# Weight sums in whole tiles, shared out anew over the stages, and rotation angles behind the first token tiles

**Profiler page.** The page is one execution under the profiler, slowest core; times in us unless marked ns, Lnnn a source line. Parts: engine busy times, 40 slices in busy tenths (PEclk is TensorE's granted clock), DMA queues, the critical chain, the costliest instruction groups (busy, mean ns, idle before and its releaser), DMA issues. The chain is left out here.

```text
span 2615.7 us, 32778 instructions; the slowest of 8 cores (2581.8 to 2615.7 us)
## 1 busy us (share of the span) xinstructions
PE 2043.5 (78%) x11820; PEld 1113.5 (43%) x11820; DVE 1407.8 (54%) x1584; ACT 891.4 (34%) x1343; POOL 214.0 (8%) x336
## 2 busy tenths in 40 slices
PE   0226564677767677579999999999999777799997
PEld 0124332565656562234444444444444323344443
DVE  3566186343434332317666767676767477745453
ACT  1247366565656542222333333323211144100000
POOL 0000000000000000000111011101000022211010
PEclk9967876898989898889999999999999899899998
DMA  5875686888787759948888888888654389766652
GB/s 154 265 233 174 128 201 167 186 178 178 173 175 171 175 127 293 279 182 290 290 297 293 284 294 289 296 292 297 224 192 169 119 307 330 265 202 205 217 174 79
DMA packets 113633, 578.24 MB, mean 221 GB/s; under 512 B 13378, under 2 KB 13634, under 8 KB 73154
## 3 DMA queue, kind: packets, MB, share of 16 engines
q0 software_dynamic: 45616, 231.76, 32.4%
q1 hardware_dynamic: 48274, 273.09, 31.8%
q10 hardware_dynamic: 19584, 71.31, 9.3%
HBM read 581.35 MB, written 50.33 MB: 241 GB/s over the span
## 5 line engine op out<-in xcount | busy, mean ns | idle before, releaser
L1318 PE MATMUL pg<-k1r,wgut 128*128 128x512 bf16 x2048 | 452.7, 379 | 0.0
L1318 PE MATMUL pu<-k1r,wgut 128*128 128x512 bf16 x2048 | 452.5, 379 | 0.0
L908 PE MATMUL pw<-wob,wg_b 128*128 128x256 bf16 x2048 | 273.7, 292 | 140.2 <-ACT wcb L1017 95.2
L1495 PE MATMUL pd<-k,wdt 128*128 128x512 bf16 x1536 | 336.2, 382 | 13.9 <-DVE hq L1569 8.1
L1318 PEld LDWEIGHTS pu<-k1r,wgut 128*128 128x128 bf16 x2048 | 200.5, 98 | 241.5
L1318 PEld LDWEIGHTS pg<-k1r,wgut 128*128 128x128 bf16 x2048 | 200.4, 98 | 241.6 <-issue 0.3
L908 PEld LDWEIGHTS pw<-wob,wg_b 128*128 128x128 bf16 x2048 | 205.0, 104 | 190.0 <-issue 156.3
L1334 ACT ACTIVATE gst<-hst 128x1024 f32<-128x1024 f32 x64 | 67.6, 1057 | 577.8 <-DVE hst L1390 577.8
L1495 PEld LDWEIGHTS pd<-k,wdt 128*128 128x128 bf16 x1536 | 151.1, 98 | 199.1 <-issue 20.9
L205 DVE TENSOR_REDUCE ppcol<-ppv 128x1 f32<-128x1024 f32 x128 | 151.9, 1213 | 130.4 <-DMA ppv<-wgu 130.2
L220 ACT ACTIVATE pp_dump<-ppa 128x1024 bf16<-128x1024 f32 x128 | 135.5, 1058 | 147.0 <-DMA ppa<-wgu 141.8
(11 more groups left out here) (205 smaller groups left out, 2176.8 us busy)
## 6 DMA issues: line engine op xcount, KB each, us to landing
wguf<-wgu SPq DMA_DIRECT2D x128, 1024.0 KB, 7.4
ppa<-wgu ACTq DMA_DIRECT2D x128, 512.0 KB, 7.6
ppv<-wgu SPq DMA_DIRECT2D x128, 512.0 KB, 8.8
wds<-wd POOLq DMA_DIRECT2D x64, 1024.0 KB, 9.4
wdf<-wd SPq DMA_DIRECT2D x64, 1024.0 KB, 8.8
wob<-wo POOLq DMA_DIRECT2D x32, 1024.0 KB, 11.9
h_spill<-hst POOLq DMA_DIRECT2D x64, 512.0 KB, 4.7
hq<-h_spill POOLq DMA_DIRECT2D x64, 512.0 KB, 6.7
```

Source lines behind the costliest of these rows:

```text
L908: mm = t.matmul(pw[:, 0:256], wg_b[ft][:, 128 * i:128 * (i + 1)], wo_b[un % 2][:, 256 * i:256 * (i + 1)], start=i == 0, stop=i == 15)
L1318: mm = t.matmul(heads(bank[:, 512 * th:512 * (th + 1)], 4), wgu_t[k % NWT][:, 128 * c:128 * (c + 1)], k1r4[:, 4 * th:4 * (th + 1), c, :], ...
L1495: mm = t.matmul(pd[cc % 4][:, 512 * th:512 * (th + 1)], wd_t[k % NDT][:, 128 * fl:128 * (fl + 1)], k2[f][:, 512 * th:512 * (th + 1)], star ...
```

**Starting point.**

| what | value |
|---|---|
| time, median of 3 runs | 2608.08 us (2607.03 to 2615.2) |
| the profiled execution's own time | 2617.25 us |
| its span on the slowest core (core 7) | 2615.7 us; cores 2581.8 to 2615.7 us |
| busy share of the span | PE 78%, PEld 43%, DVE 54%, ACT 34% |
| DMA | 578.24 MB, mean 221 GB/s |
| a sum of a half tile, DVE, line 205 | 1213 ns, 128 times |
| a sum of a half tile, ACT, line 220 | 1058 ns and 187 ns to read the sum, 128 times |
| DVE idle before line 205, for its loads | 130.2 us |
| ACT idle before line 220, for its loads | 141.8 us |
| PE idle in the output stage, for line 1224 | 58.0 us |

**Computes.**

```python
# per batch row; t = 2048 tokens, C = 2048, F = 8192
def _layernorm(x, axis=-1, eps=1e-5): ...
def _quant_weight(w):
    scale = jnp.clip(jnp.mean(jnp.abs(w)), EPS, None)
    wq = jnp.clip(jnp.round(w / scale), -1.0, 1.0) * scale
    return w + jax.lax.stop_gradient(wq - w)
def _quant_act(x):
    scale = 127.0 / jnp.clip(jnp.max(jnp.abs(x), axis=-1, keepdims=True), EPS, None)
    xq = jnp.clip(jnp.round(x * scale), -128.0, 127.0) / scale
    return x + jax.lax.stop_gradient(xq - x)
def bitlinear(x, w):
    return jnp.einsum('btc,oc->bto', _quant_act(x), _quant_weight(w))
...
xn = _layernorm(x, axis=-1)
# attention: 16 heads of 128, partial rotation of q and k by cos, sin of pos * inv,
# a window of 512 with a sink, plus attention to 128 compressed blocks;
# then two weight products, Wg by group and Wo
attn = _L0_attn_ref(xn, ...)
# feed-forward: h = bitlinear(xn, w_gate_up); a, b = split(h)
#               ffn = bitlinear(silu(a) * b, w_down)
x = x + attn + _L0_ffn_ref(xn, w_gate_up, w_down)
```

**Patch.** VectorE's sums take whole tiles of 128 x 2048 (two buffers in place of three of half the size): 32, 8, 32 and 16 tiles in the four stages. ScalarE's loads are whole tiles into one buffer, summed as two halves in place: 32, 8, 32 and 8 halves. In half tiles the stages have 96, 24, 96 and 40. The angle inputs, the angles and the sink terms are moved behind the first token tiles, and the identity has a semaphore of its own.

```diff
--- before.py
+++ after.py
@@ -120,9 +120,10 @@
 I16 = mybir.dt.int16
 NVA = 129
 
-PPV = [0, 32, 44, 92, 128]
-PPA = [0, 24, 44, 92, 128]
-NPV, NPA = 3, 2
+
+PPV = [0, 32, 40, 72, 88]
+PPA = [0, 32, 40, 72, 80]
+NPV = 2
 NSUM = PPV[-1] + PPA[-1]
 
 
@@ -186,19 +187,16 @@
 
     ppes = es.enter_context(ExitStack())
     s_plv = [sem(f"s_plv{i}") for i in range(NPV)]
-    s_pla = [sem(f"s_pla{i}") for i in range(NPA)]
+    s_pla = sem("s_pla")
     s_ppv, s_ppa = sem("s_ppv"), sem("s_ppa")
-    pp_v = [_sb(ppes, nc, f"ppv{i}", [128, 1024]) for i in range(NPV)]
-    pp_a = [_sb(ppes, nc, f"ppa{i}", [128, 1024]) for i in range(NPA)]
-    pp_dump = _sb(ppes, nc, "pp_dump", [128, 1024], BF16)
-
-    def half_tile(k):
-        return dram["wgu"][128 * (k // 2):128 * (k // 2 + 1), 1024 * (k % 2):1024 * (k % 2 + 1)]
+    pp_v = [_sb(ppes, nc, f"ppv{i}", [128, 2048]) for i in range(NPV)]
+    pp_a = _sb(ppes, nc, "ppa", [128, 2048])
 
     def pp_load_v(s, n):
         if n >= NPV:
             s.wait_ge(s_ppv, n - NPV + 1)
-        s.dma_start(out=pp_v[n % NPV][:], in_=half_tile(n)).then_inc(s_plv[n % NPV], 16)
+        s.dma_start(out=pp_v[n % NPV][:], in_=dram["wgu"][128 * n:128 * (n + 1), :]
+                    ).then_inc(s_plv[n % NPV], 16)
 
     def pp_sum_v(v, n):
         v.wait_ge(s_plv[n % NPV], 16 * (n // NPV + 1))
@@ -206,26 +204,24 @@
                      apply_absolute_value=True).then_inc(s_ppv, 1)
 
     def pp_load_a(a, n):
-        if n >= NPA:
-            a.wait_ge(s_ppa, n - NPA + 1)
-        a.dma_start(out=pp_a[n % NPA][:], in_=half_tile(PPV[-1] + n)
-                    ).then_inc(s_pla[n % NPA], 16)
-
-    def pp_sum_a(a, n):
-
-        a.wait_ge(s_pla[n % NPA], 16 * (n // NPA + 1))
         if n:
-            a.wait_ge(s_ppa, n)
+            a.wait_ge(s_ppa, 2 * n)
         k = PPV[-1] + n
-        a.activation(pp_dump[:], pp_a[n % NPA][:], AF.Abs,
-                     accum_out=ppcol[:, k:k + 1]).then_inc(s_ppa, 1)
-        if n + NPA < PPA[-1]:
-            pp_load_a(a, n + NPA)
-
-
-    s_aux, s_iota = sem("s_aux"), sem("s_iota")
+        a.dma_start(out=pp_a[:], in_=dram["wgu"][128 * k:128 * (k + 1), :]).then_inc(s_pla, 16)
+
+    def pp_sum_a(a, m):
+
+        half = pp_a[:, 1024 * (m % 2):1024 * (m % 2 + 1)]
+        a.wait_ge(s_pla, 16 * (m // 2 + 1))
+        k = PPV[-1] + m
+        a.activation(half, half, AF.Abs, accum_out=ppcol[:, k:k + 1]).then_inc(s_ppa, 1)
+        if m % 2 and m + 1 < PPA[-1]:
+            pp_load_a(a, m // 2 + 1)
+
+
+    s_idn, s_aux, s_iota = sem("s_idn"), sem("s_aux"), sem("s_iota")
     s_cv, s_ca, s_ct = sem("s_cv"), sem("s_ca"), sem("s_ct")
-    NAUX = 9
+    NAUX = 7
     LTH = float(np.log(THETA) / 32.0)
 
     k_bf = _sb(kvl, nc, "k_bf", [128, KVN], BF16)
@@ -281,11 +277,12 @@
     with nc.Block() as block:
         @block.sync
         def _(s):
-            for dst, name in ((identb, "ident"), (identf, "identf"), (tri, "tri"),
-                              (kvalid, "kvalid"), (qnw, "qnw"), (knw, "knw"),
-                              (sinkr, "sink"), (pos, "pos")):
+            s.dma_start(out=identb[:], in_=dram["ident"]).then_inc(s_idn, 16)
+            pp_load_v(s, 0)
+            for dst, name in ((pos, "pos"), (kvalid, "kvalid"), (qnw, "qnw"), (knw, "knw"),
+                              (sinkr, "sink"), (identf, "identf"), (tri, "tri")):
                 s.dma_start(out=dst[:], in_=dram[name]).then_inc(s_aux, 16)
-            for n in range(PPV[0], PPV[1]):
+            for n in range(1, PPV[1]):
                 pp_load_v(s, n)
 
         @block.gpsimd
@@ -298,10 +295,11 @@
                 if i == 1:
                     g.iota(iot[:], [[1, 32]], base=0, channel_multiplier=0,
                            allow_small_or_imprecise_dtypes=True).then_inc(s_iota, 1)
+                if i == 2:
                     g.dma_start(out=wkv[:], in_=dram["wkv"]).then_inc(s_wkv, 16)
-                if i == 7:
+                if i == 6:
                     g.dma_start(out=wqc[:], in_=dram["wqc"]).then_inc(s_wqc, 16)
-                if i == 13:
+                if i == 12:
                     g.dma_start(out=wcp0[:], in_=dram["wcomp"][:, 0:4096]
                                 ).then_inc(s_wcp[0], 16)
 
@@ -360,12 +358,14 @@
                                   start=c == 0, stop=c == NCH - 1)
                 mm.then_inc(s_qcm, 1)
 
-            t.wait_ge(s_cv, 1)
-            t.wait_ge(s_aux, 128)
-            t.matmul(pc0[:, 0:H], onesq[0:1, :], sinkr[:], start=True,
-                     stop=True).then_inc(s_ct, 1)
+            t.wait_ge(s_idn, 16)
             for i in range(NVT):
                 turn_x(i)
+                if i == 2:
+                    t.wait_ge(s_cv, 1)
+                    t.wait_ge(s_aux, 16 * NAUX)
+                    t.matmul(pc0[:, 0:H], onesq[0:1, :], sinkr[:], start=True,
+                             stop=True).then_inc(s_ct, 1)
                 if i > NOT:
                     turn_k1(i - NOT - 1)
                 if i >= 5:
@@ -417,18 +417,10 @@
                              bias=epsln[:, 0:1]).then_inc(s_std, 1)
 
             pp_load_a(a, 0)
-            pp_load_a(a, 1)
             tiles = list(range(PPA[0], PPA[1]))
             a.wait_ge(s_iota, 1)
             a.activation(inv[:], iot[:], AF.Exp, scale=-LTH).then_inc(s_ca, 1)
-            a.wait_ge(s_ct, 1)
-            a.copy(sinkrep[:], pc0[:, 0:H]).then_inc(s_ca, 1)
-            a.wait_ge(s_ca, 2)
-            a.activation(esink[:], sinkrep[:], AF.Exp).then_inc(s_ca, 1)
-            a.wait_ge(s_cv, 14)
-            a.activation(sink_[:], ang2, AF.Sin, scale=TWO_PI).then_inc(s_ca, 1)
-            a.wait_ge(s_cv, 22)
-            a.activation(cosk[:], ang2, AF.Sin, scale=TWO_PI).then_inc(s_ca, 1)
+            a.wait_ge(s_cv, 2)
             deviation(0)
             for i in range(NVT):
                 j = i - NOT
@@ -453,8 +445,19 @@
                     out_kv((i - 7) // 2)
                 if i >= 14:
                     out_qc(i - 14)
-                for n in range(2 if j < 0 else 1):
+                for n in range(2):
                     pp_sum_a(a, tiles.pop(0))
+                if i == 3:
+                    a.wait_ge(s_ct, 1)
+                    a.copy(sinkrep[:], pc0[:, 0:H]).then_inc(s_ca, 1)
+                    a.wait_ge(s_ca, 2)
+                    a.activation(esink[:], sinkrep[:], AF.Exp).then_inc(s_ca, 1)
+                if i == 4:
+                    a.wait_ge(s_cv, 14)
+                    a.activation(sink_[:], ang2, AF.Sin, scale=TWO_PI).then_inc(s_ca, 1)
+                if i == 6:
+                    a.wait_ge(s_cv, 22)
+                    a.activation(cosk[:], ang2, AF.Sin, scale=TWO_PI).then_inc(s_ca, 1)
             out_xn(NVT - 1)
             out_k1(QT - 1)
             spill_k1(QT - 2)
@@ -516,15 +519,18 @@
             ch.inc(v.memset(onesq[:], 1.0))
             ch.inc(v.memset(epsln[:], LN_EPS))
             ch.inc(v.memset(ppcol[:], 0.0))
-            v.wait_ge(s_aux, 128)
-            ch.inc(v.tensor_scalar(kqw[:], knw[:], qnw[:, 0:1], SCALE, ALU.mult, ALU.mult))
-            v.wait_ge(s_ca, 1)
-            ch.inc(v.tensor_tensor(heads(ang, NKV),
-                                   pos[:].unsqueeze(2).broadcast_to([128, NKV, 32]),
-                                   inv[:].unsqueeze(1).broadcast_to([128, NKV, 32]),
-                                   op=ALU.mult))
-            ch.inc(v.memset(angw, 0.0))
-            for shift in range(2):
+            def angle_inputs():
+                v.wait_ge(s_aux, 16 * NAUX)
+                ch.inc(v.tensor_scalar(kqw[:], knw[:], qnw[:, 0:1], SCALE, ALU.mult, ALU.mult))
+                v.wait_ge(s_ca, 1)
+                ch.inc(v.tensor_tensor(heads(ang, NKV),
+                                       pos[:].unsqueeze(2).broadcast_to([128, NKV, 32]),
+                                       inv[:].unsqueeze(1).broadcast_to([128, NKV, 32]),
+                                       op=ALU.mult))
+                ch.inc(v.memset(angw, 0.0))
+                v.tensor_copy(v3[:, :, 128:129], kvalid[:].unsqueeze(2))
+
+            def angles(shift):
                 v.wait_ge(s_cv, ch.n)
                 if shift:
                     v.wait_ge(s_ca, 4)
@@ -544,14 +550,18 @@
                 ch.inc(v.tensor_scalar(angw, ang2, -1.0, 0.5, ALU.mult, ALU.is_gt))
                 v.wait_ge(s_cv, ch.n)
                 ch.inc(v.tensor_tensor(ang2, ang2, angw, op=ALU.add))
-            v.tensor_copy(v3[:, :, 128:129], kvalid[:].unsqueeze(2))
+
             stats(0)
             for i in range(NVT):
                 if i + 1 < NVT:
                     stats(i + 1)
                 normalise(i)
-                for n in range(3 if i < NOT else 1):
+                for n in range(2):
                     pp_sum_v(v, tiles.pop(0))
+                if i == 1:
+                    angle_inputs()
+                if i in (2, 4):
+                    angles(i // 2 - 1)
     ps1.close()
     ph1.close()
```

(12 more changed lines are left out.)

**Outcome.** New time over old: 0.9587, so faster.

The changed kernel takes 2505.39 us (median of 4 runs, 2501.37 to 2511.86) beside 2611.43 us for the kernel before in the same comparison: a ratio of 0.9587, 95% interval 0.9551 to 0.9624. That is 106 us off, where 50 were forecast, and it lies under the range given.

The account below looks back on a forecast made before the run. The prediction took transfers to bound the output stage before, TensorE after, and transfers to pace the first stage. Output -74, first +34, attention -8 and query -2 gave -50 us: 2558 us, range 2530 to 2592.

Parts of the forecast that it names:

- 74 us off the output stage: Output stage: with 32 of 72 half tiles taken out, TensorE sets the stage again, 512 matmuls needing 108 us; 74 us off.
- 34 us more in the first: First stage: 20 MB more to transfer puts the last normalisation near 275 us; the stage ends some 34 us later.
- 8 off the attention stage: Attention stage: one of three ScalarE sums per head goes, 16 times 1.24 us, half where TensorE waits for evictions; 8 us off.
- 2 off the query stage: Query stage: 8 half tiles of transfers fewer, but VectorE (DVE) gains 4 us of sums; 2 us off.
- The mean rate assumed up to the last normalisation: First stage: DMA at 280 GB/s, a little under the best slice (289), so 73 MB take 261 us.
- late loads that convert to bf16: First stage: the late casting loads, which moved less, shift the last normalisation from 261 to near 275 us.
- The bytes: First stage: about 52 MB move today up to the last normalisation; 20 MB more were to make 73 MB.
- the tail behind the last normalisation: First stage: about 40 us of matmuls follow the last token tile's normalisation today.
- The early start: First stage: with angles and small loads no longer ahead, the first tile is normalised near 11 us instead of 42.6.
- The reason given for the old length: Output stage before: it waits for transfers, later slices managing 48 matmuls in 20 us with the DMA 0.92 to 0.98 busy.
- The strongest way to the other side: First stage at only 202 GB/s: 73 MB take 360 us, cost over 120 us, time about 2640 us; slower overall given 0.08.

**Why the prediction had the direction right and half the size of the result.**

The forecast was a sum over four stages: 74 us off the output stage, 34 us more in the first, 8 off the attention stage, 2 off the query stage. The output stage came out in size. The two large misses are the attention stage, by 30 us, and the first stage, by 29 us.

- The attention stage was to give 8 us: one of three ScalarE sums a head, 16 times 1.24 us, half of it on TensorE's path (which makes 9.9, put at 8). It gave 38.4. This is the step that failed most, in two ways. The price of a sum left out what ScalarE does with it: it issued a load per sum, three a head before and one after. In the trace after the change the eviction behind a sum begins 1.04 us after the sum has begun, and 1.64 us where an issue stands between, so an issue costs 0.6 us. One sum and two issues a head are 2.24 us, 36 us in 16 heads (an estimate from these rows). And not half but nearly all of it lay on the path, since TensorE cannot begin the next weight product in its one bank until ScalarE has copied the last one out: its wait for these copies fell from 95.1 to 64.8 us. With the third sum and all three issues back, and 3 us of waiting for loads (median of the cores), the stage took 525.6 us instead of 491.0 (529.4 before), and the kernel 2541.98 us. The other way round, taking just one sum with its issue from each head of the kernel before gave 18 us of the 26 that the two take by these rows; there VectorE's fourth sum made ScalarE wait elsewhere, 18 us in the median of the cores. No run changed the issues without the sums; how the gain divides between them rests on the rows alone.
- The first stage was to end 34 us later and ends 5.3 us later. The mean rate assumed up to the last normalisation, 280 GB/s, was right: 279 on the slowest core. Three terms were wrong. 14 us were put on top for late loads that convert to bf16 and "moved less"; but from 200 to 253 us, up to the last normalisation, the DMA of that core still moved 286 GB/s. The bytes were put at 73 MB and were 70.6, another 8 us. And the tail behind the last normalisation, taken to stay as long, shrank from 43.3 to 37.6 us; why stays open. Nor did the forecast name what brought the rate there. With VectorE's whole tiles fetched as halves the DMA moves 271 GB/s from 40 to 240 us instead of 294, the last normalisation comes 14 us later and the kernel takes 2520.1 us. The Trainium skill, in "DMA: Bandwidth & Descriptors", section "Measured (HBM→SBUF, 128 partitions, SWDGE, issued from GpSimd)", has a rule for this: "Batch DMAs to ≥1 MiB for ≥75% of peak." By that rule 1 MiB requests should beat those of half the size, and this pair of runs agrees in direction: 294 beside 271 GB/s with all eight cores loading. The section's figures are for one core alone and loads issued by GpSimd; here SyncE issues them.
- The early start was right in kind: the first tile came at 21.4 us instead of 40.9, not at 11. With the angles in front again the first tile came 13 us later, the first stage ended 9.1 us later, gate-up began 6.4 us later and the kernel took 2516.12 us, 11 more; its worth is not known more closely than that.
- The output stage was to lose 74 us, with TensorE setting its length again. Its matmuls now take 110.2 us instead of 186.6, 76.4 us less: right in size. The reason given for the old length, that the stage waits for transfers, was too loose, and the row that it leaned on for a busy DMA (0.98) is the one in which the matmuls still kept their pace, 86 in 20 us. When 32 half tiles were put back into this stage, one ScalarE sum behind each eviction and the rest on VectorE, the matmuls still took 110 us. So at equal bytes they do not have to suffer; what held them before are the sums that stood ahead of each eviction in ScalarE's order, up to three, 31 of 36 waiting for their loads (108.1 us in all). That the forecast still hit the size is in part luck: whatever is taken to have held the matmuls back, without it TensorE's own 108 us are left. The two kernels differ in the number of ScalarE's sums in this stage (16 instead of 36), in buffers and in the size of the loads too, so the order alone was not shown.
- The query stage was to give 2 us and cost 2.1; no run bears on it.

The main cause of the outcome, then: fewer sums and load issues of ScalarE stand ahead of the evictions that TensorE waits for. In the attention stage that is worth 38.4 us, of which 34.6 came back with them. In the output stage it can account for a part only: from the first matmul there to gate-up it takes 76.5 us less (207.4 to 130.9), of which 41.9 came back with 32 half tiles put back, as a wait for the total; the other 35 did not come back with the bytes, and no run isolates them. The first stage took 21 MB more for 5.3 us. The runs that put its parts back account for that: 32 of the 40 half tiles taken out again make it end 22.0 us sooner, so 40 cost some 27 us (an estimate in proportion), the early start takes off 9.1 and the whole transfers 14.1.

Of the 109.7 us by which gate-up begins sooner, the parts put back one at a time give 35.7 (ScalarE's third sum and its issues), 20.5 (the shares of the first and output stages), 19.0 (whole transfers) and 6.4 (angles), 81.6 together if they simply add. The 28 us that are left were not isolated; ScalarE's order in the output stage, which none of these four put back, is the likely place.

The strongest way to the other side, a first stage that draws only 202 GB/s, did not happen.

**What to carry to other kernels.**

When work is moved onto or off an engine, price all that it does in that engine's program order: the instruction, its read, the load that it issues, the gap behind it. The trace gives that price as the time from the start of the work to the start of what stands behind it. Where another engine waits for the very next instruction, such as an eviction from a single bank, count the price in full. Before adding bytes to a stage, read whether its DMA already runs at the rate that other stages of the same trace reach; a stage below it can take more for less than the bytes would cost at that rate (here 16.8 MB for 22 us, where 279 GB/s would need 60), and larger requests can raise the rate.

**What the runs showed of the hardware that was not expected.**

- A load issued by ScalarE costs ScalarE time: the issue took 0.33 us in its queue, with 0.51 us idle before the eviction behind it. From the start of the sum to the start of the eviction it is 1.64 us with an issue between, and 1.04 us in the same trace without one.
- In the output stage before, TensorE stood idle 58.0 us for evictions, its granted clock was 0.69 to 0.91 in the 20 us windows from 1000 to 1140 us (means between the levels of 1.2 and 2.4 GHz), and its 512 matmuls were busy 132.4 us. After, without these waits, the clock was 1.00 (the 2.4 GHz level) and the same matmuls were busy 110.7 us.
- Halving each of VectorE's transfers, with the same bytes in all and the same buffers, lowered the first stage's rate from 294 to 271 GB/s (40 to 240 us).
- One whole-tile buffer, refilled only after both halves are summed, made ScalarE wait for no load in the attention stage with two sums a head, and 62 us with three (core 1).
